# Semaphores that count from zero, merged loads in another order, and GpSimd's order in a kernel of gated attention and two local-attention layers

## What was changed

`FIRST` becomes 0 and the three loops of semaphore increments in the first block go. The loads of the second branch, 35 transfers on one semaphore, become 9 for the bias products and the hidden weights w1 (`hidden_loads`, with their own semaphore), and 12 others behind them. The bias products on TensorE wait for the nine alone. The rounding of the position keys goes from GpSimd to ScalarE. On VectorE, `mean_square(0)` goes behind the folding of the maps, and `mean(0)` and one mask copy go behind `heads(0)`. GpSimd makes layer 1's tables in batch 1 and splits layer 1's `wqkv` in batch 2, both before in batch 3. In the seam GpSimd does `rstd(1, B - 1)` before `fill(-2)` and no longer behind it.

```diff
@@ -26,7 +26,7 @@
 W = 64
 HID = int(D * 4 * 2 / 3)
 HCH = [(0, 128), (128, 128), (256, HID - 256)]
-FIRST = 1
+FIRST = 0
 TAU = float(np.float32(D) ** np.float32(0.5))
 MASKED = -1e30
 QUADS = [(i, q) for i in range(NT) for q in range((i + 4) // 4)]
...
@@ -216,25 +216,32 @@
         weight_loads = [(wg[:], a["L0_attn_W_g"]), (wv[:], a["L0_attn_W_v"]),
                         (woa[:], a["L0_attn_W_o"].rearrange("(m p) n -> p m n", p=P))]
         table_loads = [(causalf, a["c_causal"]), (masksf, a["c_masks"])]
-        later_loads = [(centre[:], a["c_centre"]), (rot, a["c_rot"]), (wqkv, a["L0_ffn_wqkv"][0])]
+        m3 = HCH[2][1]
+        bias = a["L0_ffn_b1"]
+        hidden_loads = [
+            (w1[:], a["L0_ffn_w1"].rearrange("l d n -> d l n")),
+            (lnv[:, :, 0:1], a["L0_ffn_ln_g"].rearrange("l (p o) -> p l o", o=1)),
+            (lnv[:, :, 1:2], a["L0_ffn_ln_b"].rearrange("l (p o) -> p l o", o=1)),
+        ]
+        for g in range(2):
+            hidden_loads += [
+                *((b1c[:, l, 3 * g:3 * g + 2], bias[l][g * HID:g * HID + 2 * P].rearrange("(c p) -> p c", p=P)) for l in range(L)),
+                (b1c[0:m3, :, 3 * g + 2:3 * g + 3], bias[:, g * HID + 2 * P:(g + 1) * HID].rearrange("l (p o) -> p l o", o=1)),
+            ]
+        later_loads = [
+            (rot, a["c_rot"]), (wqkv, a["L0_ffn_wqkv"][0]),
+            (qks[:, :, 0, :], a["L0_ffn_q_scale"].partition_broadcast(P)),
+            (qks[:, :, 1, :], a["L0_ffn_k_scale"].partition_broadcast(P)),
+            (b2[:].unsqueeze(2), a["L0_ffn_b2"].rearrange("l (p o) -> p l o", o=1)),
+            (centre[:], a["c_centre"]),
+        ]
         for l in range(L):
             later_loads += [
-                (w1[:, l, :], a["L0_ffn_w1"][l]),
-                (lnv[:, l, 0:1], col(a["L0_ffn_ln_g"][l])), (lnv[:, l, 1:2], col(a["L0_ffn_ln_b"][l])),
-                (qks[:, l, 0, :], a["L0_ffn_q_scale"][l].partition_broadcast(P)),
-                (qks[:, l, 1, :], a["L0_ffn_k_scale"][l].partition_broadcast(P)),
+                (w2[:, l, 0:2, :], a["L0_ffn_w2"][l][0:2 * P, :].rearrange("(c p) d -> p c d", p=P)),
+                (w2[0:m3, l, 2, :], a["L0_ffn_w2"][l][2 * P:HID, :]),
                 (wo[:, l], a["L0_ffn_wo"][l].rearrange("(m p) n -> p m n", p=P)),
-                (b2[:, l:l + 1], col(a["L0_ffn_b2"][l])),
             ]
-            for c, (o, m) in enumerate(HCH):
-                later_loads += [
-                    (w2[0:m, l, c, :], a["L0_ffn_w2"][l][o:o + m, :]),
-                    (b1c[0:m, l, c:c + 1], col(a["L0_ffn_b1"][l][o:o + m])),
-                    (b1c[0:m, l, 3 + c:4 + c], col(a["L0_ffn_b1"][l][HID + o:HID + o + m])),
-                ]
-
-        seeded = list(loop_semaphores.values())
-        share = len(seeded) // 3
+
         with nc.Block() as block:
             @block.sync
             def _(sp):
@@ -245,23 +252,11 @@
             def _(act):
                 act.dma_start(xin[:].unsqueeze(1), x_dram[:, 0:1]).then_inc(x_in, 16)
 
-            @block.tensor
-            def _(pe):
-                for s in seeded[0:share]:
-                    pe.sem_inc(s, FIRST)
-
-            @block.vector
-            def _(dve):
-                for s in seeded[share:2 * share]:
-                    dve.sem_inc(s, FIRST)
-
             @block.gpsimd
             def _(pool):
                 nc.gpsimd.memset(XS[:, 0:B, 0:1], 0.0).then_inc(s_init, 1)
                 nc.gpsimd.memset(mhalf[:], -0.5).then_inc(s_init, 1)
                 nc.gpsimd.memset(mean1[:], 1.0 / P).then_inc(s_init, 1)
-                for s in seeded[2 * share:]:
-                    pool.sem_inc(s, FIRST)
                 pool.wait_ge(s_init, 3)
 
         (xsq_d, ms_r, mean_r, own_sum, rx_r, xn_r, xcf_r, xcm_r, xc_r, xn_t, xt_r, xtr_r, qa_mm, p1_mm, p2_mm, qa_r,
@@ -299,8 +294,10 @@
                     sp.dma_start(dst, src).then_inc(s_vecs, 16)
                 for dst, src in table_loads:
                     sp.dma_start(dst, src).then_inc(s_tables, 16)
+                for dst, src in hidden_loads:
+                    sp.dma_start(dst, src, allow_slow_non_contiguous=True).then_inc(s_hidden, 16)
                 for dst, src in later_loads:
-                    sp.dma_start(dst, src).then_inc(s_load2, 16)
+                    sp.dma_start(dst, src, allow_slow_non_contiguous=True).then_inc(s_load2, 16)
 
                 def load_tokens(b):
 
@@ -347,18 +344,16 @@
                     nc.gpsimd.tensor_tensor(yrs[:], yvar[:], mhalf[:, 0:TC], ALU.pow).then_inc(rstd_r, 1)
 
                 def first_weights():
-                    pool.wait_ge(s_key, 16)
-                    nc.gpsimd.tensor_copy(KEY_main[:], KEYF[:]).then_inc(s_own, 1)
-                    pool.wait_ge(s_own, 1)
+                    pool.wait_ge(s_ident, 2)
                     nc.gpsimd.tensor_tensor(KEY_rest[:], KEYF[:], KEY_main[:].bitcast(F32), ALU.subtract).then_inc(s_split, 1)
                     pool.wait_ge(s_weights, 16 * len(weight_loads))
                     pool.wait_ge(s_maps, 16 * len(map_loads))
                     g = vecs[:, 0:1].to_broadcast([P, V])
                     nc.gpsimd.tensor_tensor(wg[:], wg[:], g, ALU.mult).then_inc(s_own, 1)
                     nc.gpsimd.tensor_tensor(wv[:], wv[:], g, ALU.mult).then_inc(s_split, 1)
+                    pool.wait_ge(s_own, 1)
+                    nc.gpsimd.tensor_copy(wg_main[:], wg[:]).then_inc(s_own, 1)
                     pool.wait_ge(s_own, 2)
-                    nc.gpsimd.tensor_copy(wg_main[:], wg[:]).then_inc(s_own, 1)
-                    pool.wait_ge(s_own, 3)
                     nc.gpsimd.tensor_tensor(wg_rest[:], wg[:], wg_main[:].bitcast(F32), ALU.subtract).then_inc(s_split, 1)
 
                 def centred_outputs():
@@ -378,19 +373,19 @@
                     pool.wait_ge(w_split, n)
                     nc.gpsimd.tensor_tensor(rest, whole, main.bitcast(F32), ALU.subtract).then_inc(q_split, 1)
 
-                def split_wqkv(l):
-                    split(4 * l + 1, wqkv, wqkv_main[:, l, :], wqkv_rest[:, l, :])
-
-                def split_hidden(l):
+                def split_wqkv(l, n):
+                    split(n, wqkv, wqkv_main[:, l, :], wqkv_rest[:, l, :])
+
+                def split_hidden(l, n):
 
                     m = HCH[2][1]
                     pool.wait_ge(s_c1, 1)
                     nc.gpsimd.tensor_tensor(w1[:, l, :], w1[:, l, :], lnv[:, l, 0:1].to_broadcast([P, 2 * HID]),
                                             ALU.mult).then_inc(s_w1, 1)
                     pool.wait_ge(s_w1, l + 1)
-                    split(4 * l + 2, w1[:, l, :], w1_main[:, l, :], w1_rest[:, l, :])
-                    split(4 * l + 3, w2[:, l, 0:2, :], w2_main[:, l, 0:2, :], w2_rest[:, l, 0:2, :])
-                    split(4 * l + 4, w2[0:m, l, 2, :], w2_main[0:m, l, 2, :], w2_rest[0:m, l, 2, :])
+                    split(n, w1[:, l, :], w1_main[:, l, :], w1_rest[:, l, :])
+                    split(n + 1, w2[:, l, 0:2, :], w2_main[:, l, 0:2, :], w2_rest[:, l, 0:2, :])
+                    split(n + 2, w2[0:m, l, 2, :], w2_main[0:m, l, 2, :], w2_rest[0:m, l, 2, :])
 
                 token_scale(0)
                 first_weights()
@@ -408,8 +403,9 @@
                 rstd(1, 0)
                 rest_of_positions(2, 1)
                 centred_tokens(1)
-                split_wqkv(0)
+                split_wqkv(0, 1)
                 squares(2)
+                tables(1)
                 token_scale(2)
                 rstd(0, 1)
                 rest_of_positions(0, 2)
@@ -417,8 +413,10 @@
                 rstd(1, 1)
                 rest_of_positions(2, 2)
                 centred_tokens(2)
-                split_hidden(0)
+                pool.wait_ge(s_rest, 16)
+                split_wqkv(1, 2)
                 squares(3)
+                split_hidden(0, 3)
                 token_scale(3)
                 rstd(0, 2)
                 rest_of_positions(0, 3)
@@ -426,10 +424,7 @@
                 rstd(1, 2)
                 rest_of_positions(2, 3)
                 centred_tokens(3)
-                tables(1)
-                pool.wait_ge(s_rest, 16)
-                split_wqkv(1)
-                split_hidden(1)
+                split_hidden(1, 6)
                 pool.wait_ge(q_split, 8)
                 nc.gpsimd.memset(XS[:, B:2 * B, 0:1], 0.0).then_inc(s_init, 1)
                 pool.wait_ge(s_init, 4)
@@ -439,8 +434,8 @@
                     rstd(0, B - 1)
                     fill(-4)
                     fill(-3)
+                    rstd(1, B - 1)
                     fill(-2)
-                    rstd(1, B - 1)
 
                 last_batch["pool"] = last
 
@@ -535,6 +530,8 @@
                     act.dma_start(dst, src).then_inc(s_weights, 16)
                 act.wait_ge(s_maps, 16 * len(map_loads))
                 nc.scalar.activation(identr[:], ident[:], ACT.Copy).then_inc(s_ident, 1)
+                act.wait_ge(s_key, 16)
```

(19 more changed lines are left out.)

## What the kernel has to compute

```python
# first branch
xt = x * rsqrt(mean(x*x) + 1e-6) * g_ln
q, k, v = xt @ W_q / tau, xt @ W_k, xt @ W_v
scores = (q + xl_u) @ k.T + rel_shift((q + xl_v) @ (sinusoid(T, D) @ W_r).T) - 1e30 * above_diagonal
x = layernorm(x + (softmax(scores) @ v * silu(xt @ W_g)) @ W_o)
# second branch, twice in l
h = shift_token(y)
q, k, v = split(h @ wqkv[l]); q, k = l2norm(q) * qs[l], l2norm(k) * ks[l]
q, k = rotary_xpos(q, k)
y = y + local_attention(q, k, v) @ wo[l]
h = layernorm(shift_token(y)) * ln_g[l] + ln_b[l]
a, g = split(h @ w1[l] + b1[l])
y = y + (a * gelu(g)) @ w2[l] + b2[l]
# end
out = layernorm(x + y)
```

## Where the time went without the edit

| | before |
|---|---|
| median of the runs | 971.96 us |
| the profiled execution | 967.07 us, span 965.2 us |
| TensorE busy / weight loads | 868.4 us (90%) / 702.1 us |
| VectorE, ScalarE, GpSimd busy | 703.1, 608.8, 554.0 us |
| granted TensorE clock, mean | 0.964 |
| TensorE busy and clock, 0 to 26 us | 13.08 of 26 us, 0.99 |
| the same, 26 to 33 us | 1.07 of 7 us, 0.50 |
| the same, 33 to 73 us | 39.24 of 40 us, 0.88 |
| the same, 200 to 217 us | 16.58 of 17 us, 1.00 |
| the same, 217 to 246 us | 18.27 of 29 us, 0.85 |
| the same, 246 to 460 us | 213.70 of 214 us, 1.00 |

### Its profile

One profiled execution on the slowest core, in us unless ns is written; L12 is line 12 of the kernel. 1 busy time (PEld: TensorE's weight loads), 2 busy tenths in 40 slices (PEclk: granted clock), 3 DMA queues, 4 the chain that ended last, 5 costly groups with the idle time before them and its releaser, 6 DMA issues.

```text
span 965.2 us, 21746 instructions
## 1 busy us (share of the span) xinstructions
PE 868.4 (90%) x8575; PEld 702.1 (73%) x8575; DVE 703.1 (73%) x1082; ACT 608.8 (63%) x1341; POOL 554.0 (57%) x304
## 2 busy tenths in 40 slices
PE   4799999996999999999879996999999999789872
PEld 3687778774788888888766765888888888656551
DVE  5356666667799999999724559899999999325775
ACT  1244343443688888888747755888888887656550
POOL 3515343556577677767505568677766776126664
PEclk9699999999899999999989999999999999979996
DMA  7200100001122212211100001211222111100001
GB/s 245 55 1 22 33 23 1 22 1 34 24 46 46 46 35 46 47 39 38 39 1 12 12 1 45 47 41 40 47 45 47 35 35 35 23 1 1 22 22 43
DMA packets 29054, 33.77 MB, mean 35 GB/s; under 512 B 6514, under 2 KB 17692, under 8 KB 28700
## 3 DMA queue, kind: packets, MB, share of 16 engines
q1 hardware_dynamic: 27068, 29.91, 12.9%
q10 hardware_dynamic: 1888, 2.49, 0.8%
HBM read 9.05 MB, written 2.10 MB: 12 GB/s over the span
## 4 chain that ended last, share of the span: by engine, by line
PE 75%; DVE 8%; POOL 6%; issue 4%; ACT 4%; SPq 2%; DMA 0%; POOLq 0%; ACTq 0%; DVEq 0%
PE ps L1347 7%; PE ps L1468 7%; PE ps L1434 6%; PE ps L1414 6%; PE ps L1371 6%; PE ps L1338 5%; PE ps L1339 4%; PE ps L1340 4%; PE ps L1398 3%; PE ps L1694 3%; PE ps L1690 3%; PE ps L1691 2%; PE ps L1365 2%; SPq L303 2%; PE ps L825 2%
## 5 line engine op out<-in xcount | busy, mean ns | idle before, releaser
L1174 POOL TENSOR_TENSOR qkr<-rc,rs 128x1024 f32<-128x1024 f32 x64 | 152.2, 2378 | 119.2 <-DVE qkn L1292 117.5
L1176 POOL TENSOR_TENSOR rn<-ss,mhalf 128x16 f32<-128x16 f32 x64 | 186.3, 2911 | 27.9 <-DVE ss L1314 27.2
L1201 ACT ACTIVATE prb<-ps,nmx 128x128 f32<-128x128 f32 x512 | 138.7, 390 | 1.0 <-DVE nmx L1263 0.9
L1193 ACT ACTIVATE pT<-ps 128x512 f32<-128x512 f32 x128 | 77.9, 608 | 68.4 <-PE ps L1347 68.4
L1278 DVE TENSOR_TENSOR rc<-ps,tcos 128x1024 f32<-128x1024 f32 x64 | 78.3, 1224 | 29.6 <-PE ps L1340 29.4
L1338 PE MATMUL ps<-wqkv_main,hT_rest 128*128 128x512 f32 x192 | 88.5, 461 | 4.1 <-ACT sq L1233 4.1
L1263 DVE TENSOR_REDUCE nmx<-ps 128x4 f32<-128x512 f32 x128 | 82.2, 683 | 11.4 <-PE ps L1371 11.4
L1292 DVE TENSOR_TENSOR qkn<-qkr,rn 128x1024 f32<-128x1024 f32 x64 | 84.6, 1322 | 5.9 <-POOL rn L1176 5.8
L1347 PE MATMUL ps<-ident,prb 128*128 128x128 f32 x512 | 84.2, 288 | 2.4 <-ACT oT L1215 1.4
L1468 PEld LDWEIGHTS ps<-VA,pT 128*64 128x64 f32 x1024 | 65.6, 139 | 23.3 <-issue 22.8
L1284 DVE TENSOR_TENSOR rs<-ps,tsin 128x512 f32<-128x512 f32 x128 | 81.8, 680 | 0.0
(11 more groups left out here) (199 smaller groups left out, 2249.0 us busy)
## 6 DMA issues: line engine op xcount, KB each, us to landing
VA<-VB SPq DMA_DIRECT2D x128, 130.0 KB, 2.3
hT<-XS SPq DMA_DIRECT2D x32, 128.0 KB, 2.3
out<-VB SPq DMA_DIRECT2D x8, 256.0 KB, 2.3
XS<-in_L_ffn_wqkv SPq DMA_DIRECT2D x2, 768.0 KB, 4.3
xin<-in_L_attn_x SPq DMA_DIRECT2D x3, 512.0 KB, 4.0
rel_q<-in_c_rel ACTq DMA_DIRECT2D x1, 1024.0 KB, 7.5
XS<-in_c_rot SPq DMA_DIRECT2D x1, 1024.0 KB
w<-in_L_ffn_w SPq DMA_DIRECT2D x2, 341.0 KB
```

The lines of the kernel that those rows point to most:

```text
L1174: nc.gpsimd.tensor_tensor(qkr[:], rc[:], rs[:], ALU.add).then_inc(add_r, 1)
L1176: nc.gpsimd.tensor_tensor(rn16[:, j % 2, :], ss16[:, j % 2, :], mhalf[:], ALU.pow).then_inc(rn_r, 1)
L1201: last = nc.scalar.activation(prb[:, j % 2, k, :], ps[:, BS + f, h * P:(h + 1) * P], ACT.Exp, bias=nmx[:, k:k + 1])
```

## On the chip

New time over old: 0.9848, so faster.

The changed kernel takes 956.5 us (median of 4 runs, 953.0 to 957.23); the kernel before, on the same chip, took 972.44 us (965.32 to 974.08). The ratio is 0.9848, 95% interval 0.9815 to 0.9882: about 1.5% faster, 15.9 us by the two medians. The profiled execution took 957.23 us, with a span of 955.4 us against 965.2 us, so the two traces differ by 9.8 us only. The other 6.1 us of the medians lie in executions without a trace: the profiled one of the kernel before was 5.4 us under its median, that of the changed kernel 0.7 us over it. The kernel before was run 29 times more beside the experiments; over all its 33 runs the median is 969.3 us, and by that the gain is about 13 us.

What follows compares the result with a forecast made beforehand. TensorE, 90% busy over the span, was taken as the bound, with time to regain only where it idles or runs at the lower clock. Terms 2.5 + 9 + 4.5 = 16 us gave 956 us, range 948 to 965.

Steps and rivals of the forecast that it cites:

- The start: First block: without counting, the second block's loads issue about 3.3 us earlier; 2.5 us taken as gain.
- Batch 0: First batch: bias products find their data, ending the 6.24 us wait and following half clock; 9 us of 10.1 us surplus.
- The seam: First seam: root before second-branch work starts the spread about 5.5 us earlier, that branch's power ends 1 us later; 4.5 us.
- GpSimd's work moved between batches: Table products and second wqkv split move from batch 3 into batches 1 and 2; no gain taken.
- The feared way to the other side: Bias loads drain late, seam passes to the later power, VectorE contention moves into fuller batches; only start left, about 970 us.

Runs made afterwards that it cites:

- run 29: A count, not a label: the unchanged kernel before, run 29 times more beside the experiments; median 970.16 us in 19 runs, 967.7 us in 10 more.

## Looking back

### Why the time was right and two of its terms were not

The forecast was 956 us and the kernel took 956.5 us. The main cause of the gain is that two long waits of TensorE went. One was 7.01 us at the first seam, before the spread, the products that take GpSimd's last reciprocal root of the first branch. With only GpSimd's order there put back, the changed kernel took 963.74 us, 0.42% under the kernel before in place of 1.52%. The other was 6.24 us before the bias products in batch 0; with only the new loads, the kernel before became 0.93% faster (0.56 to 1.29%). The forecast was a sum of three terms, 2.5 + 9 + 4.5 = 16 us. In the traces the places are told apart by marks: the end of the first query products, the second batch's first residual product, and the two last reciprocal roots of the first branch.

- **The start, forecast 2.5 us.** In the traces of before and after, the first query products ended 0.26 us earlier. The reason that was seen is right: VectorE no longer waits for the counting. The step that failed is that 2.5 of the 3.3 us by which the later loads are issued earlier would reach the queries, "the chain of squares, scale and transposes" keeping its length. VectorE started at 5.19 for 6.60 us, 1.4 us earlier and no more, because then the tokens land, whose load was issued in the first block in both kernels. The first query product still started 1.1 us earlier (15.21 for 16.30 us). Another 0.8 us went in the query products, which came to full clock at 19.8 us and not at about 18.6 us. With counting from zero as the only edit, they ended 1.7 us earlier, the second batch's product came 2.4 us earlier, and the kernel was 0.56% faster.
- **A longer scaling in that chain, not foreseen and cheap.** Moving the rounding of the keys to ScalarE lets GpSimd's subtraction start at 9.83 us, just ahead of VectorE's scaling at 9.90 us, which then took 3.36 us and not 1.67 us. The Trainium skill, "SBUF — State Buffer", section "Who interferes with whom", says that a VectorE instruction with two SBUF inputs contends with a GpSimd instruction that reads SBUF, and that issue order decides who blocks. The trace agrees: the subtraction took 2.35 us, and VectorE, which started second, was the one held up, to 13.26 us. In the kernel before, VectorE started first, and the subtraction took 3.21 us. The price was about 0.6 us at the start of the query products, which began at 14.57 us with the orders of the start put back. It does not settle when they end: another trace with the long scaling, 3.35 us, ended them at 20.32 us, and the trace with counting from zero alone and the short scaling at 20.23 us.
- **Batch 0, forecast 9 us.** From the queries to the second batch's product the trace won 2.6 us; with the new loads alone it was 5.5 us, and no kernel that ran won more than 5.9 us there. The wait did go. The step that failed was to take nearly all of the 10.1 us by which batch 0 exceeded a later batch as the doing of the wait and of a half clock that follows from it. Without the wait the clock was still half from 28 to 34 us (0.50 granted), and the second set of bias products took 2.27 us as before. The small first tiles go on pausing TensorE, 1.36 and 1.59 us in the changed kernel, which is the likely reason and was not tested alone. Of the 2.9 us by which the changed kernel's trace won less than the new loads alone, 1.6 us are not a property of its code: another trace of the same instructions won 4.2 us there, and with 1.3 us more at the start it had the second batch's product 2.9 us earlier.
- **The seam, forecast 4.5 us.** Measured 5.42 us between the two reciprocal roots (23.77 to 18.35 us), and 5.41 us back when that order alone was undone. The wait shrinks each time, but the full gain in the stretch does not come each time: the four traces with the root last took 23.76 or 23.77 us, the four with the root first 18.35, 18.37, 21.17 and 21.22 us. In the last two the gate products ahead of the wait ran at half clock (3.75 us in place of 1.96 us) behind the same pause of 0.78 us, and one of them is a kernel whose seam is the changed kernel's. So the term was right in its mechanism, and 4.5 us lies between what the traces show.
- **GpSimd's work moved between batches, forecast nothing.** Batches 1 to 3 took 0.42 us less, so nothing to speak of.

The terms thus came to 8.7 us by the traces up to the last root, 9.8 us to the end, where 16 us were forecast. The medians agree with the forecast because the kernel before spread further upward in runs without a trace, and because its four runs beside the changed kernel were slower than its 29 others (972.44 us against 970.16 and 967.7 us). Its time goes with the mean granted clock: beside the experiments it took 965.2 to 967.0 us in the seven runs with a clock of 0.965 or more, and 979.0 us in one with 0.948. The changed kernel's four runs had clocks of 0.967 to 0.972 and took 953.0 to 957.2 us. At 0.967, the one clock that both reached, the times are 965.15 and 956.89 us, 8.3 us apart, one run each.

The higher clock is in part the gain itself. From 26 to 33, 33 to 73 and 217 to 246 us, where the change works, the granted clock was 0.50, 0.88 and 0.85 before and 0.52, 0.91 and 0.94 after. An estimate from these rows is that they make 0.004 of the 0.007 between the means of the two traces (0.964 and 0.971). So a comparison at a like clock counts the change too low. That the two waits raise the clock further is likely and in part shown: with the root order at the seam alone, the clock reached 0.967 to 0.970 in six of ten runs, which the kernel before reached in one of 29 (0.967), and with that order undone in the changed kernel it was 0.958 to 0.967. Where behind the seam those runs lose the time stays open, as no trace was kept of them. So it is partly luck that the number was right: batch 0 was forecast too large, and the part that the clock adds in runs without a trace was left out.

The feared way to the other side did not come. The b1 loads of 4-byte elements had landed by 25.27 us, when the bias products started without a wait, though the queue that issues them stood for 7.32 us over six of them. The power of the second branch, now behind the root, held nobody up for long: VectorE took its result at 239.01 us, 0.1 us after it ended and with no idle before, which is 24.8 us after the first root in place of 30.9 us.

Two finer theories on batch 0 are not settled. Keeping GpSimd off VectorE at tile 3 cut that instruction from 2.03 to 0.49 us, and putting the orders of the start back removed two pauses of 1.6 us; each trace had the second batch's product 3.6 and 4.1 us earlier than the changed kernel's. Against the other trace of the unchanged code, only 0.7 and 1.2 us remain, and neither kernel's time can be told from the changed kernel's (ratios to before 0.9859 and 0.9851 against 0.9848).

### What to carry to other kernels

A wait of the busiest engine is worth its own length in the stretch, as at the seam; the excess of the stretch over a steady one is not its price, because here the clock stayed at half behind the place of the wait without it too. Put the short link of the critical chain ahead of long work on a side engine, and give early consumers a semaphore for just the loads that they use. Before a difference of 3 us in one trace is explained by an order of instructions, look at a second trace of the same code. Put the kernel before beside the changed one often enough: its median moved from 972.4 us in four runs to 967.7 us in ten.

### What the runs showed of the hardware

- The clock's changes are not fixed by the program. The same instructions reached full clock at about 16.5 us in one execution and 19.8 us in another. In the first, a pause of 0.81 us was followed by matmuls at full clock; in the second, a pause of 1.77 us by six of them at 0.53 to 0.77 us, half clock, before 0.39 us returned. The Trainium skill, "TensorE: Matmul & The Clock Gate", section "What's actually happening", says that the number of matmuls at the low clock varies from one run of a kernel to another; these two traces agree, with 3.3 us between them.
- The same four gate products behind the same pause of 0.78 us took 1.96 us in one trace and 3.75 us in another, with the code of the seam the same.
- VectorE's scaling in SBUF by a value per row took 0.49 us alone and 2.03 us when GpSimd had started a product of 1.89 us 0.14 us before it.
- With 36 semaphores counted up on TensorE's queue, as many on VectorE's and 37 on GpSimd's, VectorE's first instruction waited until 6.60 us, by the profile for TensorE's; without any of them the tokens' landing at 5.19 us held it.
